# Layer 2 of a graph network: reusing transposed score blocks, and the mask row on GpSimd

## What was changed

Score blocks on and above the diagonal are multiplied as before. ScalarE copies each block right of the diagonal from PSUM into a new buffer `ST` (`keep`), and when the mirrored block is needed, TensorE transposes the kept one into PSUM instead of multiplying. `ST` has 92 places; rows 8 and later use places of earlier blocks again. It lies over buffers that the layer needs only at its start. The left-hand operand is read from `HH` and `HL` directly, and the staging copies are gone. The mask row is made on GpSimd, two buffers ahead of VectorE. In the main loop ScalarE's order becomes: `high` of groups 0 and 1 with `keep` of chunks 0 and 1 between, `high` of groups 2 and 3, the exponential, `keep` of chunks 2 and 3, and the sums. Loop bookkeeping and the moved buffer declarations are left out of this diff.

```diff
+        with ExitStack() as lay:
+            ST = sb(lay, "ST", [P, 92 * P])
...
+        def kept_block(r, b):
+
+            if r >= NT // 2:
+                r, b = r - NT // 2, b - NT // 2
+            return sum(NT - 1 - q for q in range(r)) + b - r - 1
+
+        def keeps(t, c):
+
+            return max(t + 1, c * TC) < c * TC + TC
+
+        def kept_until(t, c):
+
+            return sum(keeps(r, d) for r in range(t + 1) for d in range(NC) if (r, d) <= (t, c))
...
-            def score(t, s, c):
-
-                if c == 0:
-                    pe.wait_ge(staged, t + 1)
+            def score(t, c):
+
                 if t >= 1:
                     pe.wait_ge(masked, (t - 1) * NC + c + 1)
-                cols = slice(c * CW, c * CW + CW)
-                for k in range(DK):
-                    for n, (a, b) in enumerate(((SH, HH), (SH, HL), (SL, HH))):
-                        last = pe.matmul(PS[:, c, :], a[:, s, k, :], b[:, k, cols],
-                                         start=(k == 0 and n == 0), stop=(k == DK - 1 and n == 2))
+                    pe.wait_ge(kept, kept_until(t - 1, max(c, t // TC)))
+                first = max(t, c * TC)
+                if first < c * TC + TC:
+                    off = (first - c * TC) * P
+                    for k in range(DK):
+                        rows = slice(t * P, t * P + P)
+                        cols = slice(first * P, c * CW + CW)
+                        for n, (a, b) in enumerate(((HH, HH), (HH, HL), (HL, HH))):
+                            last = pe.matmul(PS[:, c, off:], a[:, k, rows], b[:, k, cols],
+                                             start=(k == 0 and n == 0), stop=(k == DK - 1 and n == 2))
+                for r in range(c * TC, min(t, c * TC + TC)):
+                    at = kept_block(r, t) * P
+                    last = pe.transpose(PS[:, c, (r - c * TC) * P:(r - c * TC) * P + P],
+                                        ST[:, at:at + P], ident[:, :])
                 last.then_inc(scored, 1)
...
-                pe.wait_ge(job_dve, last)
-                score(0, 0, c)
+                pe.wait_ge(job_act, max(last, edges_done[0], edges_done[c]))
+                pe.wait_ge(job_dve, max(last, edges_done[0], edges_done[c]))
+                score(0, c)
...
+            def high(t, g):
+                act.wait_ge(turned, t * NU + g + 1)
+                act.activation(WH[:, UJ * g:UJ * g + UJ, :].rearrange("p t i -> p (t i)"),
+                               PS[:, 4 + g % 2, :], ACT.Copy).then_inc(turned_high, 1)
+
+            def keep(t, c):
+
+                if keeps(t, c):
+                    act.wait_ge(masked, t * NC + c + 1)
+                    b = max(t + 1, c * TC)
+                    n = (c * TC + TC - b) * P
+                    at = kept_block(t, b) * P
+                    act.activation(ST[:, at:at + n], PS[:, c, CW - n:CW], ACT.Copy).then_inc(kept, 1)
+
+            act.wait_ge(bias_added1, NT)
+            act.wait_ge(logits_ready, NT)
+            for c in range(NC):
+                keep(0, c)
             exponent(0, 0)
-            high(0, 0)
-            exponent(1, 1)
-            high(1, 1)
-            exponent(2, 0)
-            high(2, 0)
-            exponent(3, 1)
-            sum_dots(act, 0)
-            high(3, 1)
-            exponent(4, 0)
-            sum_dots(act, 1)
-            for g in range(2, NT // 2 - 1):
-                for s in (1, 0):
-                    high(g * 2 + 1 - s, 1 - s)
-                    exponent(g * 2 + 2 - s, s)
-                    sum_dots(act, g * 2 - 1 - s)
-            high(NT - 2, 0)
+            for t in range(1, NT - 1):
+                high(t - 1, 0)
+                keep(t, 0)
+                high(t - 1, 1)
+                keep(t, 1)
+                high(t - 1, 2)
+                high(t - 1, 3)
+                exponent(t, t % 2)
+                keep(t, 2)
+                keep(t, 3)
+                if t >= 3:
+                    sum_dots(act, t - 3)
...
+            def mask_bias(t):
+
+                pool.wait_ge(arow_loaded[t % 2], 16 * (t // 2) + 16)
+                if t >= 2:
+                    pool.wait_ge(masked, (t - 1) * NC)
+                pool.tensor_scalar(bias_m[:, t % 2, :], arow[:, t % 2, :], 0.0, NEG_BIG,
+                                   ALU.is_le, ALU.mult).then_inc(biased, 1)
...
+            mask_bias(0)
...
+            mask_bias(1)
...
+            mask_bias(2)
             inverse_root(0, 0)
+            mask_bias(3)
             inverse_root(1, 1)
             multiply(0)
             for g in range(1, NT // 2 - 1):
                 for s in range(2):
+                    mask_bias(g * 2 + s + 2)
                     inverse_root(g * 2 + s, s)
                     multiply(g * 2 + s - 1)
...
-            def stage(t, s):
-
-                if t >= 2:
-                    v.wait_ge(scored, (t - 1) * NC)
-                cols = bass.ds(t * P, P)
-                steps(v.tensor_scalar(SH[:, s, :, :], HH[:, :, cols].bitcast(F32), 1.0, None, ALU.mult))
-                v.tensor_scalar(SL[:, s, :, :], HL[:, :, cols].bitcast(F32), 1.0, None,
-                                ALU.mult).then_inc(staged, 1)
-
-            def mask_bias(t, s, turns):
-                v.wait_ge(arow_loaded[s], turns * 16 + 16)
-                steps(v.tensor_scalar(bias_m[:, :], arow[:, s, :], 0.0, NEG_BIG, ALU.is_le, ALU.mult))
-
             def mask(t, s, c):
                 cols = slice(c * CW, c * CW + CW)
                 v.wait_ge(scored, t * NC + c + 1)
-                v.tensor_tensor_reduce(S[:, s, cols], PS[:, c, :], bias_m[:, cols], 1.0, -3.0e38,
+                if c == 0:
+                    v.wait_ge(biased, t + 1)
+                v.tensor_tensor_reduce(S[:, s, cols], PS[:, c, :], bias_m[:, s, cols], 1.0, -3.0e38,
                                        ALU.add, ALU.max, mx[:, s, c:c + 1]).then_inc(masked, 1)
...
                 low(t - 1, 1 - s, 2)
                 low(t - 1, 1 - s, 3)
-                if t < NT - 1:
-                    stage(t + 1, 1 - s)
-                    mask_bias(t + 1, 1 - s, half)
                 weight_rows(t, s)
                 take_rows(t - 1, 1 - s)
...
-                if n == len(jobs) - 3:
-                    v.wait_ge(job_act, n)
-                    v.wait_ge(job_dve, n)
-                    stage(0, 0)
-                    mask_bias(0, 0, 0)
...
             v.wait_ge(logit_max, 2)
             v.tensor_scalar(small1[:, 2:3], small1[:, 1:2], -1.0, None, ALU.mult).then_inc(logit_gmax, 1)
-            stage(1, 1)
-            mask_bias(1, 1, 0)
             weight_rows(0, 0)
...
```

More of the change, by code:

```diff
@@ L557, in graph_kernel @@
             XTL = sb(lay, "XTL", [P, DK, N], F32R)
+            st_pad = sb(lay, "st_pad", [P, 8 * P])
             HH = sb(lay, "HH", [P, DK, N], F32R)
             HL = sb(lay, "HL", [P, DK, N], F32R)
-            bias_m = sb(lay, "bias_m", [P, N])
+            bias_m = sb(lay, "bias_m", [P, 2, N])
             WH = sb(lay, "WH", [P, NT, P], F32R)
+            row_dots = sb(lay, "row_dots", [P, 4, D])
             WL = sb(lay, "WL", [P, NT, P], F32R)
-            SH = sb(lay, "SH", [P, 2, DK, P], F32R)
-            SL = sb(lay, "SL", [P, 2, DK, P], F32R)
-            row_dots = sb(lay, "row_dots", [P, 4, D])
             logit = sb(lay, "logit", [P, NT])
@@ L583, in graph_kernel @@
         logit_exp, logit_sum = sem("logit_exp"), sem("logit_sum")
-        staged = sem("staged")
         scored = sem("scored")
+        kept = sem("kept")
+        biased = sem("biased")
         masked = sem("masked")
@@ L604, in graph_kernel @@
         BANKS1 = 6
+        edges_done = {c: max(n for n, j in enumerate(jobs) if j[:2] == ("edge", c)) + 1 for c in range(NC)}
+        def kept_block(r, b):
[6 more added lines that the diff above has]
+            return sum(keeps(r, d) for r in range(t + 1) for d in range(NC) if (r, d) <= (t, c))
         def job_target(job):
@@ L719, in tile @@
             def tile(t, s):
-                score(t, s, 0)
-                score(t, s, 1)
+                score(t, 0)
+                score(t, 1)
                 turn(t - 1, 1 - s, 0)
-                score(t, s, 2)
+                score(t, 2)
                 turn(t - 1, 1 - s, 1)
-                score(t, s, 3)
+                score(t, 3)
                 turn(t - 1, 1 - s, 2)
@@ L732, in _ @@
                 last = max(n for n in range(len(jobs)) if n % BANKS1 == c) + 1
-                pe.wait_ge(job_act, last)
-                pe.wait_ge(job_dve, last)
-                score(0, 0, c)
+                pe.wait_ge(job_act, max(last, edges_done[0], edges_done[c]))
+                pe.wait_ge(job_dve, max(last, edges_done[0], edges_done[c]))
+                score(0, c)
             pe.wait_ge(job_act, len(jobs))
@@ L769, in exponent @@
                                accum_out=Z[:, s:s + 1]).then_inc(exp_ready, 1)
[L771 to L775, removed]
-            exponent(0, 0)
-            high(0, 0)
```

(38 more changed lines are left out.)

## The computation

```python
node_att = jax.nn.softmax(x @ node_w, axis=0)
h = x @ edge_w
e = h @ h.T                                   # 2048 x 2048
e = jnp.where(adj > 0, e, NEG_BIG)
edge_att = jax.nn.softmax(e, axis=1)
combined_att = node_att * edge_att
support = x @ weight
output = adj * combined_att @ support
return output + bias
```

## The kernel as it stood

| what | value |
|---|---|
| time, median of 3 | 764.35 us (762.04 to 764.89) |
| profiled execution | 762.81 us, span 761.0 us |
| busy share of the span: TensorE, VectorE, ScalarE, GpSimd | 91%, 82%, 47%, 24% |
| first and last score matmul of layer 2 start at | 180.7 us, 378.2 us |
| TensorE busy between 320 and 370 us | 50.00 of 50.00 us, granted clock 1.00 |
| VectorE, ScalarE, GpSimd busy there | 42.97, 22.71, 13.58 us |
| ScalarE exponential of a tile (L768), 128x2048 | 2009 ns |
| ScalarE copy out of PSUM (L774), 128x512 | 597 ns |
| GpSimd subtraction (L1115), 128x1024 | 2759 ns |
| GpSimd four multiplications of a tile (L824), 128x256 | 4 x 803 ns |

### One profiled run, no edit

One profiled execution on the slowest core, in us unless ns is written; L12 is line 12 of the kernel. 1 busy time (PEld: TensorE's weight loads), 2 busy tenths in 40 slices (PEclk: granted clock), 3 DMA queues, 4 the chain that ended last, 5 costly groups with the idle time before them and its releaser, 6 DMA issues.

```text
span 761.0 us, 10546 instructions
## 1 busy us (share of the span) xinstructions
PE 691.9 (91%) x3976; PEld 601.5 (79%) x3976; DVE 620.9 (82%) x1088; ACT 355.7 (47%) x567; POOL 179.8 (24%) x176
## 2 busy tenths in 40 slices
PE   6579799998999999999988987997998999899994
PEld 4579799997898989999866756885886888688884
DVE  3787978988888888888989877888888888877673
ACT  2224344533243535344487758575575553344330
POOL 3752680134013132222356000001001004600000
PEclk9799999999999999999999998999899899899998
DMA  8972004000313131312213221311311344254601
GB/s 308 381 277 78 0 2 152 1 1 1 112 56 111 56 111 56 106 62 84 83 57 91 88 78 55 112 56 56 111 56 56 111 165 133 78 196 137 199 7 50
DMA packets 36228, 74.75 MB, mean 98 GB/s; under 512 B 2769, under 2 KB 9553, under 8 KB 34129
## 3 DMA queue, kind: packets, MB, share of 16 engines
q1 hardware_dynamic: 36176, 74.07, 28.4%
HBM read 71.96 MB, written 2.10 MB: 97 GB/s over the span
## 4 chain that ended last, share of the span: by engine, by line
PE 47%; DVE 21%; issue 5%; DMA 5%; ACT 3%; POOL 1%; POOLq 0%; DVEq 0%; ACTq 0%; SPq 0%
PE PS L714 11%; PE PS L688 11%; PE PS L156 8%; PE PS L1404 8%; DMA ring<-adjT 5%; PE PS L701 4%; PE PS L170 3%; DVE EM L1446 3%; DVE EL L1454 2%; PE PS L424 2%; DVE ML L1115 1%; DVE stats L184 1%; ACT ring L1156 1%; DVE ring L848 1%; ACT EH L1170 1%
## 5 line engine op out<-in xcount | busy, mean ns | idle before, releaser
L197 POOL TENSOR_TENSOR rstd<-rstd,mhalf 128x4 f32<-128x4 f32 x12 | 15.4, 1280 | 345.8 <-DVE rstd L192 345.8
L774 ACT ACTIVATE WH<-PS 128x512 fp32r<-128x512 f32 x64 | 36.5, 597 | 110.4 <-PE PS L701 110.4
L424 PE MATMUL PS<-UH,MH 128*128 128x256 f32 x256 | 75.6, 295 | 6.8 <-DVE ML L481 6.8
L1115 DVE TENSOR_TENSOR ML<-ring,MH 128x1024 fp32r<-128x1024 f32 x54 | 65.8, 1221 | 18.1 <-ACT MH L1199 17.5
L424 PE MATMUL PS<-UH,ML 128*128 128x256 f32 x256 | 74.1, 290 | 0.0
L424 PE MATMUL PS<-UL,MH 128*128 128x256 f32 x256 | 74.1, 290 | 0.0
L714 PE MATMUL PS<-UH,WH 128*128 128x256 f32 x256 | 73.7, 288 | 0.0
L714 PE MATMUL PS<-UH,WL 128*128 128x256 f32 x256 | 72.4, 283 | 0.0
L714 PE MATMUL PS<-UL,WH 128*128 128x256 f32 x256 | 72.4, 283 | 0.0
L156 PE MATMUL PS<-EH,UH 128*128 128x512 f32 x128 | 55.7, 435 | 7.2 <-DVE EL L1454 7.2
L1454 DVE TENSOR_TENSOR EL<-EM,EH 128x1024 fp32r<-128x1024 f32 x32 | 39.6, 1237 | 26.5 <-ACT EH L1170 26.5
(11 more groups left out here) (189 smaller groups left out, 2079.9 us busy)
## 6 DMA issues: line engine op xcount, KB each, us to landing
ring<-adjT SPq DMA_DIRECT2D x36, 1024.0 KB, 5.0
ring<-adj SPq DMA_DIRECT2D x16, 1024.0 KB, 4.8
A<-adjT SPq DMA_DIRECT2D x12, 1024.0 KB, 14.2
X<-x SPq DMA_DIRECT2D x4, 512.0 KB, 12.0
out<-X SPq DMA_DIRECT2D x4, 512.0 KB, 5.4
bias<-b SPq DMA_DIRECT2D x3, 128.0 KB, 4.6
A<-W_saT SPq DMA_DIRECT2D x1, 256.0 KB, 2.9
W0T_sb<-W0T SPq DMA_DIRECT2D x1, 256.0 KB, 3.8
```

Of the source, the lines that this page charges most:

```text
L424: last = pe.matmul(PS[:, 2 * c + i // 2, (i % 2) * D:(i % 2) * D + D], m[:, n % SLOTS0, cols], u[:, t, :], start=False, stop=(t == NT - 1 ...
L774: act.activation(WH[:, UJ * g:UJ * g + UJ, :].rearrange("p t i -> p (t i)"), PS[:, 4 + g % 2, :], ACT.Copy).then_inc(turned_high, 1)
L1115: eng.tensor_tensor(ML2[:, h % HS, :, :], raw, MH2[:, h % HS, :, :].bitcast(F32), ALU.subtract).then_inc(half_low, 1)
```

## On the chip

The kernel now needs 1.9% more time.

The changed kernel takes 778.40 us (median of 4 runs, 776.89 to 779.30) against 763.78 us before: ratio 1.0194, 95% interval 1.0177 to 1.0212. It is 14.6 us slower. The profiled execution spans 774.7 us, before 761.0 us.

The account below looks back on a forecast made before the run. TensorE was taken as layer 2's bound, with a second cycle of about 12.2 us limiting gains. Twelve tiles give 9.6 us, the first four about 1 us, the start nothing sure: about 10.5 us less, 754 us, range 748 to 761.

Parts of the forecast that it names:

- the forecast's sum: Whole kernel: 9.6 us from tiles 4 on, about 1 us from the first four, nothing sure at the start; about 10.5 us.
- gains nothing sure: Start of layer 2: no staging, but the first mask row comes late from GpSimd; no gain or loss counted.
- The row's size: Mask row on GpSimd: about 5.5 us, from a 128x1024 subtraction of 2.76 us; with 3.2 us of multiplications it fits in a round.
- The way to the other side: GpSimd's mask row takes some 10 us, delaying the normalisation's root: rounds about 13.5 us, 771 us total; slower by over 0.5%: chance 0.07.
- The cap on the rounds: Layer 2 rounds: a cycle of about 12.2 us limits the gain to about 0.8 us per tile from tile 4 on.
- TensorE's saving of 28 us: Layer 2: transposes replacing score matmuls cut TensorE's own work by some 28 us in all, most of it not collectable.
- a cycle of 12.2 us: Layer 2 round: weighing, VectorE's row update, normalisation, masks and splits, then last transposes before the next weighing; about 12.2 us.
- the same sum: Layer 2 cycle: 12.12 us from 327.33 to 339.45, less 0.32 us waiting for ScalarE, plus 0.44 us transposes; about 12.2 us.
- a second cycle: Layer 2 round: the cycle through weighing, VectorE and last transposes, nearly as long as TensorE's 13.04 us round; about 12.2 us.

## Review

### Why the prediction was wrong

The forecast was 754 us, faster; measured were 778.4 us, 14.6 us slower than before. That is 25.1 us away from the gain of 10.5 us in the forecast's sum. By the two profiles, 15.8 us of it are the start of the layer, 7.9 us the rounds (they gave back 2.6 us), and 1.4 us lie behind the last weighing or between the profiled runs and the medians.

**The main cause: the start of the layer, which the forecast entered as zero.** It said that the start "gains nothing sure" and saw the first mask row come late from GpSimd, without a price. In the profile of the changed kernel the first weighing starts 15.8 us later than before (212.45 against 196.69 us). The pipeline is empty there, so GpSimd's rows stand in line with everything: row 0 before the first mask and before the all-reduce, behind which ScalarE's first exponential stands in program order; a pause of 6.9 us right behind two instructions that change GpSimd's configuration; row 1 before tile 1's masks. With rows 0 and 1 alone put back on VectorE the kernel took 764.4 us, 14.0 us less; with only row 1 put back, 770.8 us. With every block multiplied again and the rows left on GpSimd it took 783.5 us, so the transposes are not the cause. The four copies of kept blocks that stand before the first exponential, which the forecast did not count either, are the likely cause of the 1.55 us by which the first weighing still came late with both rows on VectorE. The step that failed is this zero: a duration that fits in a round was taken as free, and was not laid along the path of the first two tiles, where there is no round to hide in.

**The row's size was too small.** The mask row on GpSimd was put at 5.5 us by a GpSimd subtraction of half the width, and is 7.1 us. The Trainium skill, page "GPSIMD Engine Reference", section 4.1, calls one-input elementwise work on GpSimd roughly line-rate beside VectorE. This trace disagrees for the mask row, which reads one tensor, compares and multiplies: 7.09 us against 1.22 us on VectorE; the measurement decides.

**The way to the other side was the wrong one.** The forecast's slower case was a row so long that GpSimd's root, for which the normalisation waits, comes late in every round. The root waits 1.95 us for VectorE with the row on GpSimd, and with all rows on VectorE the rounds are 12.50 us instead of 12.51. GpSimd's row costs nothing in the rounds.

**The cap on the rounds was right, its size nearly.** It was said that most of TensorE's saving of 28 us cannot be collected, since the weighing, VectorE's row update, masks and splits, and the next transposes form a cycle of 12.2 us. Rounds in the middle are 12.52 us (before 13.04), with TensorE waiting for VectorE's splits, so a round gains 0.5 us and not 0.8. The start of a weighing was read off the chain of waits, which counts from the end of the transposes before; the first matmul's own record starts 0.25 us earlier, and from there the same sum gives 12.5 us.

**Rounds past the cap were assumed to stay there; they did not.** Rounds 13 and 14 of the changed kernel took 14.12 and 10.92 us, before 13.05 and 9.90. Ahead of each, TensorE had stood idle between its short transposes (2.0 of 4 us from 374 to 378 us) and its granted clock fell from 1.00 to 0.50 (from the 2.4 to the 1.2 GHz level; the lowest means of 2 us are 0.50 and 0.55); the two weighings took 6.9 and 6.7 us instead of 5.7, and the weighing lies in the cycle. Rounds 10 and 11 of the same kernel, with TensorE idle for 1.9 and 2.2 us but the clock at 1.00, took 12.52 us. With all rows on VectorE and all blocks reused, the kernel took 762.5 us (0.9988 of before, within the noise); with the reuse limited to the first 512 columns, so that TensorE has more to do and idles about 0.2 us a round, 758.4 us (0.9931). That the clock follows TensorE's own activity is also what the Trainium skill says, page "TensorE: Matmul & The Clock Gate", Part 1; the windows agree, with 0.50 behind some of the idle stretches and 1.00 where TensorE had no long ones; which idle stretch tips it no run here shows.

### What to carry to other kernels

Price an operation that moves to a slower engine twice: in the steady round, and on the empty pipeline of the first tiles, where every wait is on the path. Once a second cycle holds the round, work taken from TensorE buys only idle time, and here its clock fell after such idle time; take away just enough to reach the second cycle. In this kernel the better cut (758.4 us, against 764.0 us before in the same comparison) keeps the mask rows on VectorE, inside its wait for the exponential, and reuses only part of the blocks.

### What the runs showed of the hardware

- A compare-and-multiply over 128x2048 float32 takes 7.1 us on GpSimd and 1.22 us on VectorE. Neither slowed the other: VectorE's 128x2048 multiplication of two SBUF tensors took 2.29 us on average before and after, and in the middle rounds it runs wholly inside GpSimd's row (342.37 to 344.66 us within 337.98 to 345.07 us), which took 7.09 us there; row 0, with VectorE idle beside it, took 7.10 us.
- GpSimd paused 5.9 us before its first all-reduce and 6.9 us before the first mask row after the two (7.3 us with every block multiplied), with nothing awaited that the profile shows. Two MODIFY_POOL_CONFIG instructions stand at the beginning of each (at 186.9 and 194.2 us in the changed kernel). The kernel before has both pairs too, at 180.4 and 189.1 us; the second pause could not be seen there, as GpSimd had nothing to do until 204.2 us. Of such a pause the Trainium skill, page "GPSIMD Engine Reference", section 2.1, says that the first call of a freshly loaded routine costs about 6 us and shows no instruction. The sizes agree, and the configuration instructions fit it; that loading is what fills the pauses was not tried.
- The clock did not fall at the same tile in each kernel, though the reuse takes the same work from TensorE and leaves it idle for the same 1.9 us in round 10 and 2.2 us in round 11: the first slow weighing was that of round 13 in the changed kernel, of round 12 with rows 0 and 1 on VectorE, and of round 11 with row 1 alone or with all rows there. What decides the round is open.
